# A graph-attention kernel: group 0's mask taken out of the periodic order, W2 loaded ahead of x, and new orders on all engines

### What does this kernel compute?

```python
def gat_layer(x, mask, W, a_src, a_dst, bias, concat):
    xl = (x @ W).reshape(B, N, H, F)
    asrc = jnp.einsum('bnhf,hf->bnh', xl, a_src)
    adst = jnp.einsum('bnhf,hf->bnh', xl, a_dst)
    e = jax.nn.leaky_relu(asrc[:, :, None, :] + adst[:, None, :, :], 0.2)
    e = jnp.where(mask[..., None], e, -1e9)
    attn = jax.nn.softmax(e, axis=1)
    out = jnp.einsum('bsdh,bshf->bdhf', attn, xl)
    return (concat over heads, or mean) + bias

mask = (adj > 0) | eye(N)
h = maximum(layernorm(x), 0)                                   # x: (64, 128, 256)
h = elu(gat_layer(h, mask, W1, att_src1, att_dst1, b1, True))  # W1: (256, 512), 4 heads
h = gat_layer(h, mask, W2, att_src2, att_dst2, b2, False)      # W2: (512, 256), 1 head
out = x + h
```

### Which lines change?

Three things.

1. The mask of group 0 leaves the periodic order: VectorE makes it at a place of its own, ahead of graph 0's hT_lo, and SP turns it at t == 2, ahead of the first small store to a_scr (graph 1's, at t = 5). The other groups' masks stay periodic.
2. The first loads of SP: W2 and the attention vectors of layer 2 stand ahead of x's second group. Loads of x for later groups move up in SP's order (group g at t = 4g - 15, with the store to a_scr of graph b at t = b + 4; before, 4g - 20 and b - 14).
3. Each engine has another order of its pieces in a step and other offsets; so have the pieces done once. No instruction is added, removed or resized.

```diff
-        FIRST, LAST = -29, 69
+        FIRST, LAST = -26, 88
...
             load_adj(0)
-            load_x(1)
             for side, a in enumerate((att_src2, att_dst2)):
                 sp.dma_start(a2_all[:, side], a.rearrange("a o -> (a o)").partition_broadcast(128))\
                   .then_inc(S["w2_in"], 16)
             sp.dma_start(w2[:, :, 0:DO], W2.rearrange("(h f) o -> f h o", h=H)).then_inc(S["w2_in"], 16)
+            load_x(1)
...
# SP, in the body
-                if t % G == 0 and group((t + 20) // G):
-                    g = (t + 20) // G
-                    if g >= 2:
-                        load_x(g)
...
-                if t % G == 0 and group((t + 12) // G):
-                    g = (t + 12) // G
+                if t % G == 2 and group((t - 6) // G) and (t - 6) // G > 0:
+                    g = (t - 6) // G
                     wait(sp, "mask_ready", g + 1)
                     wait(sp, "zpre2_ready", G * (g - MS + 1))
                     wait(sp, "zpre_ready", G * (g - MS + 1) - 1)
                     sp.dma_start(maskT[:, g % MS], neg_mask[:, g % 2].rearrange("p c n -> p (c n)"), transpose=True)\
                       .then_inc(S[f"maskT_in{g % 2}"], 16)
...
+                if t == 2:
+                    wait(sp, "mask_ready", 1)
+                    sp.dma_start(maskT[:, 0], neg_mask[:, 0].rearrange("p c n -> p (c n)"), transpose=True).then_inc(S["maskT_in0"], 16)
+                if t % G == 1 and group((t + 15) // G):
+                    g = (t + 15) // G
+                    if g >= 2:
+                        load_x(g)
...
# VectorE, in the body
+                if t == -14:
+                    dve.wait_ge(S["ident_ready"], 3)
+                    wait(dve, "adj_in0", 16)
+                    dve.scalar_tensor_tensor(out=neg_mask[:, 0], in0=adj_raw[:, 0], scalar=0.0,
+                                             in1=off_diag_neg[:, :].unsqueeze(1).to_broadcast([128, G, N]),
+                                             op0=ALU.is_le, op1=ALU.mult).then_inc(S["mask_ready"], 1)
...
-                if t % G == 1 and group((t + 19) // G):
-                    g = (t + 19) // G
-                    if g == 0:
-                        dve.wait_ge(S["ident_ready"], 3)
+                if t % G == 0 and group((t + 12) // G) and (t + 12) // G > 0:
+                    g = (t + 12) // G
                     wait(dve, f"adj_in{g % 2}", 16 * (g // 2 + 1))
                     wait(dve, f"maskT_in{g % 2}", 16 * (g // 2))
...
```

More of the change, by code:

```diff
@@ L156, in body @@
             def body(t):
-                b = t - 6
+                if t % G == 3 and group((t - 19) // G) and (t - 19) // G < NG - 1:
+                    g = (t - 19) // G
+                    wait(sp, f"col2_out{g % 2}", 16 * (g // 2 + 1))
+                    wait(sp, "zpre2_ready", G * (g - 1))
+                    sp.dma_start(arow2[:, g % 2], a2_scr[g].rearrange("s a -> (s a)").partition_broadcast(128))\
+                      .then_inc(S[f"row2_in{g % 2}"], 16)
+                if t % G == 2 and group((t - 6) // G) and (t - 6) // G > 0:
+                    g = (t - 6) // G
+                    wait(sp, "mask_ready", g + 1)
+                    wait(sp, "zpre2_ready", G * (g - MS + 1))
+                    wait(sp, "zpre_ready", G * (g - MS + 1) - 1)
+                    sp.dma_start(maskT[:, g % MS], neg_mask[:, g % 2].rearrange("p c n -> p (c n)"), transpose=True)\
+                      .then_inc(S[f"maskT_in{g % 2}"], 16)
+                b = t - 25
                 if graph(b):
@@ L160, in body @@
                     sp.dma_start(out[b], result[:, b % 4]).then_inc(S[f"stored{b % 4}"], 16)
-                b = t + 12
+                if t % G == 2 and group((t - 2) // G):
+                    g = (t - 2) // G
+                    if g >= 1:
+                        wait(sp, "mask_ready", g - 1)
+                        load_adj(g)
+                if t % G == 2 and group((t - 18) // G) and (t - 18) // G < NG - 1:
+                    g = (t - 18) // G
+                    wait(sp, "cols2_ready", g + 1)
+                    sp.dma_start(a2_scr[g], cols2[:, g % 2]).then_inc(S[f"col2_out{g % 2}"], 16)
+                b = t - 6
                 if graph(b) and b > 0:
@@ L166, in body @@
                       .then_inc(S[f"arow_in{b % 4}"], 16)
[L167 to L171, removed]
-                if t % G == 0 and group((t + 20) // G):
-                    g = (t + 20) // G
-                    if g >= 2:
-                        load_x(g)
[L176 to L182, removed]
+                b = t - 4
                 if graph(b) and b > 0:
@@ L264, in body @@
             def body(t):
[L265 to L274, removed]
+                if t == -9:
+                    w2_products()
+                if t == -5:
+                    w2_low()
+                if t % G == 1 and group((t - 5) // G) and (t - 5) // G < NG - 1:
+                    g = (t - 5) // G
                     wait(pool, "xl2_ready", G * (g + 1))
@@ L278, in body @@
                 b = t + 2
+                if graph(b):
+                    q = b % 2
+                    wait(pool, "rden_ready", b + 1)
+                    wait(pool, "turn_done", b - 1)
+                    pool.tensor_tensor(slots(prob[:, q]), slots(e[:, q]), rden[:, q].unsqueeze(2).to_broadcast([128, 4, 128]), ALU.mult)\
+                        .then_inc(S["prob_ready"], 1)
+                b = t - 7
                 if graph(b) and b < NB - G:
@@ L302, in body @@
                         .then_inc(S["zpre_ready"], 1)
[L303 to L308, removed]
+                if t == -10:
+                    w1_low()
+                b = t
                 if graph(b):
                     q = b % 2
[L311 to L314, removed]
+                    wait(pool, "h1T_ready", b + 1)
+                    wait(pool, "h1T_hi_ready", b + 1)
+                    wait(pool, "xl2_done", b - 1)
+                    pool.tensor_tensor(h1T_lo[:, q], h1T[:, q], h1T_hi[:, q].bitcast(fp32), ALU.subtract)\
+                        .then_inc(S["h1T_lo_ready"], 1)
+                if t % G == 2 and group((t + 10) // G):
+                    g = (t + 10) // G
+                    layernorm_scale(g)
             constants()
@@ L340, in body @@
                        .then_inc(S["hn_ready0"], 1)
[L341 to L358, removed]
+                b = t - 3
                 if graph(b):
@@ L368, in body @@
                                    bias=xl2[:, g % 3, c, DO + 1:DO + 2], alpha=SLOPE).then_inc(S["z2_ready"], 1)
[L369 to L385, removed]
+                b = t + 9
                 if graph(b):
@@ L452, in body @@
             def body(t):
-                if t == -24:
+                if t == -19:
                     w1_attention()
-                b = t + 21
+                if t == -8:
+                    w2_column_sums()
+                b = t + 6
+                if graph(b):
+                    q = b % 2
+                    wait(pe, "prob_ready", b + 1)
+                    wait(pe, "probT_ready", b)
+                    for a in range(4):
+                        its = slice(a * 128, (a + 1) * 128)
+                        mm = nc.tensor.transpose(p_turn[:, its], prob[:, q, its], ident[:, :])
+                    mm.then_inc(S["turn_done"], 1)
@@ new lines, in body @@
+                if t == 64:
+                    pe.wait_ge(S["diag2_ready2"], 1)
+                    wait(pe, "z2_ready", 61)
+                    nc.tensor.matmul(p_xl[:, 0, 0:128], ident_bf[:, :], maskT[:, (NG - 1) % MS, G - 2, :], start=True, stop=False)
+                    nc.tensor.matmul(p_xl[:, 0, 0:128], ones[:, :], hn[:, 0, 0:128], start=False, stop=True)\
+                      .then_inc(S["score2_done2"], 1)
+                b = t + 5
+                if graph(b):
+                    q = b % 2
+                    wait(pe, "probT_ready", b + 1)
+                    wait(pe, "h1T_hi_ready", b)
+                    for h in range(H):
+                        mm = nc.tensor.matmul(p_o1[:, h * 128:(h + 1) * 128],
+                                              xl[:, b % XS, h // HALF, (h % HALF) * F:(h % HALF + 1) * F],
+                                              probT[:, q, h * 128:(h + 1) * 128], start=True, stop=True)
+                    mm.then_inc(S["o1_done"], 1)
@@ new lines, in body @@
+                b = t + 4
+                if graph(b):
+                    q = b % 2
+                    if b == 0:
+                        pe.wait_ge(S["w2_lo_ready"], 1)
+                    wait(pe, "h1T_hi_ready", b + 1)
+                    wait(pe, "xl2_ready", b)
+                    for h in range(H):
+                        for n, w in enumerate((w2_hi, w2_lo)):
+                            nc.tensor.matmul(p_xl2[:, 0:YW], h1T_hi[:, q, h * 128:(h + 1) * 128], w[:, h, :],
+                                             start=(h == 0 and n == 0), stop=False)
@@ new lines, in body @@
```

(147 more changed lines are left out.)

357 lines of the change are left out of this document (104 added, 253 removed).

### What did one profiled run look like?

The page is one execution under the profiler, slowest core; times in us unless marked ns, Lnnn a source line. Parts: engine busy times, 40 slices in busy tenths (PEclk is TensorE's granted clock), DMA queues, the critical chain, the costliest instruction groups (busy, mean ns, idle before and its releaser), DMA issues.

```text
span 357.0 us, 10501 instructions
## 1 busy us (share of the span) xinstructions
PE 338.6 (95%) x2671; PEld 325.5 (91%) x2671; DVE 320.0 (90%) x990; ACT 331.4 (93%) x1237; POOL 300.6 (84%) x312
## 2 busy tenths in 40 slices
PE   3878899999999999999999999999999999998985
PEld 3867899999999999999999999999999999987873
DVE  2588899989999999999999999999999999977886
ACT  3489999999999999999999999999999999999752
POOL 2639889999989989898989989898989999898640
PEclk9999999999999999999999999999999999999999
DMA  7457444726476455736475564556465343441223
GB/s 200 138 141 164 114 116 103 160 71 165 104 180 133 98 174 106 172 85 189 121 176 134 123 148 121 139 134 163 121 173 140 112 103 109 90 128 59 52 80 125
DMA packets 59148, 46.08 MB, mean 129 GB/s; under 512 B 22856, under 2 KB 49104, under 8 KB 59088
## 3 DMA queue, kind: packets, MB, share of 16 engines
q1 hardware_dynamic: 59072, 45.40, 50.9%
q10 hardware_dynamic: 16, 0.00, 0.0%
HBM read 34.74 MB, written 8.55 MB: 121 GB/s over the span
## 4 chain that ended last, share of the span: by engine, by line
PE 69%; ACT 9%; issue 6%; POOL 6%; DVE 6%; DMA 3%; SPq 1%; DVEq 0%; POOLq 0%; ACTq 0%
PE p_xl L482 13%; PE p_o L552 12%; PE p_xl L465 7%; PE p_xl L523 6%; PE p_xl L502 6%; PE p_turn L563 6%; PE p_o L490 6%; POOL zpre L300 4%; PE p_hT L571 3%; PE p_xl L468 3%; PE p_xl L505 3%; ACT z L396 3%; ACT e L406 2%; PE p_o L545 2%; DVE h1T_hi L652 1%
## 5 line engine op out<-in xcount | busy, mean ns | idle before, releaser
L406 ACT ACTIVATE e<-z,minus_top 128x128 f32<-128x128 f32 x256 | 113.4, 615 | 0.0
L271 POOL TENSOR_TENSOR h1T_lo<-h1T,h1T_hi 128x512 fp32r<-128x512 f32 x64 | 82.0, 1281 | 18.6 <-ACT z L367 8.3
L396 ACT ACTIVATE z<-zpre,xl 128x128 f32<-128x128 f32 x256 | 95.1, 608 | 0.8 <-POOL zpre L300 0.4
L300 POOL TENSOR_TENSOR zpre<-arow,maskT 128x512 f32<-128x512 f32 x63 | 90.4, 1435 | 3.3 <-DMA arow<-a_scr 2.8
L406 ACT ACTIVATION_READ_ACCUMULATOR e<-z,minus_top 128x1 f32 x256 | 89.1, 415 | 0.0
L313 POOL TENSOR_TENSOR prob<-e,rden 128x512 f32<-128x512 f32 x64 | 67.2, 1050 | 6.2 <-DVE rden L628 6.2
L552 PE MATMUL p_o<-probT,xl 128*128 128x128 f32 x512 | 68.4, 276 | 1.0 <-DVE h1T_hi L652 1.0
L482 PE MATMUL p_xl<-w_hi,h1T_hi 128*128 128x258 f32 x256 | 64.8, 286 | 0.5 <-DVE xl L716 0.5
L482 PE MATMUL p_xl<-w_lo,h1T_hi 128*128 128x258 f32 x256 | 64.0, 282 | 0.0
L552 PEld LDWEIGHTS p_o<-probT,xl 128*128 128x128 f32 x512 | 62.1, 191 | 1.7 <-ACT probT L357 1.2
L636 DVE SCALAR_TENSOR_TENSOR h1T<-elu_exp,p_o 128x512 f32<-128x512 f32 x64 | 43.5, 679 | 12.6 <-ACT elu_exp L417 11.2
(11 more groups left out here) (103 smaller groups left out, 956.1 us busy)
## 6 DMA issues: line engine op xcount, KB each, us to landing
arow<-a_scr SPq DMA_DIRECT2D x78, 256.0 KB, 4.1
out_dram<-result SPq DMA_DIRECT2D x64, 128.0 KB, 3.5
xs<-in_x_dram SPq DMA_DIRECT2D x15, 512.0 KB, 6.0
adj_raw<-in_adj_dram SPq DMA_DIRECT2D x16, 256.0 KB, 4.6
a_scr<-xl SPq DMA_DIRECT2D x63, 2.0 KB, 3.1
arow<-in_L_gnn_W_dram SPq DMA_DIRECT2D x2, 256.0 KB, 3.2
w<-in_L_gnn_W_dram SPq DMA_DIRECT2D x1, 512.0 KB, 7.3
xs<-in_x_dram SPq DMA_DIRECT2D x1, 384.0 KB, 5.4
```

The costliest lines, as they stand in the source:

```text
L271: pool.tensor_tensor(h1T_lo[:, q], h1T[:, q], h1T_hi[:, q].bitcast(fp32), ALU.subtract)\
L300: pool.tensor_tensor(slots(zpre[:, q]), arow[:, b % 4].rearrange("p (s a) -> p a s", a=4), maskT[:, g % MS, c].unsqueeze(1).to_broadcast([ ...
L396: last = act.activation(z[:, q, its], zpre[:, q, its], ACT.Prelu, bias=xl[:, b % XS, 1, FEAT + a:FEAT + a + 1], alpha=SLOPE)
L406: last = act.activation(e[:, q, its], z[:, q, its], ACT.Exp, bias=minus_top[:, q, a:a + 1], accum_out=den[:, q, a:a + 1])
```

### What were the times without the change?

| | before |
|---|---|
| time, median of 3 runs (lowest to highest) | 359.13 us (358.18 to 359.31) |
| profiled execution: its time, its span | 358.82 us, 357.0 us |
| TensorE: busy, share of the span | 338.6 us, 95% |
| ScalarE (ACT) | 331.4 us, 93% |
| VectorE (DVE) | 320.0 us, 90% |
| GpSimd (POOL) | 300.6 us, 84% |
| granted TensorE clock | 1.0 throughout |
| DMA | 46.08 MB, mean 129 GB/s |

### What happened to the run time?

The edit cost 0.51% of the run time.

| | before | changed |
|---|---|---|
| median of 6 runs each (lowest to highest) | 359.50 us (358.18 to 359.84) | 361.35 us (360.79 to 362.47) |
| ratio, 95% interval | | 1.0051 [1.0028, 1.0074] |
| profiled execution: its time, its span | 358.82, 357.0 us | 360.79, 359.0 us |

The kernel became slower by 1.85 us where 357.3 us was forecast. Two more measurements of the changed kernel, on two chips, gave 1.0164 [1.012, 1.0207] and 1.0073 [1.0044, 1.0103], with single runs from 359.94 to 366.93 us: it also spreads more than the kernel before. Ratios compare fast runs alone; two of the ten runs of the third measurement (365.93 and 366.10 us) were in a slower state and count in no ratio.

The account below looks back on a forecast made before the run. ScalarE was taken as the limit in the middle, at 5.06 us a graph, unchanged. From 359.1 us, 1.8 came off at the start and 0 at the tail, giving 357.3 us, range 353.8 to 360.4.

Parts of the forecast that it names:

- The change takes no instruction out of the period: Middle of the span: 64 graphs cost what they cost before, 5.06 us each, so no gain or loss there.
- The rival that led to the other side: Middle: a new periodic order leaves ScalarE waiting 0.05 us per graph, 3.2 us in all, giving 360.5; slower had chance 0.24.
- The new order keeps the distances between stages: Tail after the last graph's scores: distances stay the same within one step, counted as 0 with 2 us either way.
- The start gains 1.8 us: Start: graph 1's row issued about 1.4 us or more earlier and W2's load 1.5 to 2 us; gain taken as 1.8.
- The second weight split on GpSimd: Start: it now stands ahead of graph 1's sum and may eat some of the gain; no size given.
- Three more loads of x: Start, SP's queue: they stand ahead of the mask's transpose, named as counting against the gain; no size given.

Follow-up runs that it names:

- Two edits of the large loads: Changed kernel with x's later loads 12 steps later: 365.57 us (362.62 with layer 2's row ahead); with row ahead, x and adjacency loads two and one steps later: 361.08 us.

### Why was the prediction wrong?

**The main cause: layer 2's row of scores lost its slack, and ScalarE its full middle.** The kernel went from 359.50 to 361.35 us where 357.3 was forecast. The changed order of SP puts the small store of a group's layer-2 scores behind the mask's transpose, a result store and the adjacency load. In groups 0 to 12 the broadcast load that follows that store went out 6 to 9.6 us after GpSimd began to copy the scores, instead of 1.6 to 3.8, and 3.4 to 6.3 us ahead of its use, instead of 5.6 to 7.8. A late issue or a slow trip of the store then holds up GpSimd's layer-2 sum, the layer-1 sum behind it and ScalarE: GpSimd waited 3.1, 3.1 and 2.9 us in three or four places, and the changed kernel lost 1.44, 2.23 and 1.17 us between graph 3 and graph 63 in its three profiled executions. With only that store and load moved ahead again, GpSimd had no such wait and the loss was -0.02 and 0.08 us in two profiled executions. On one chip the time fell with that edit from 364.98 to 360.89 us, more than these waits account for.

In the slower of these executions not all of the 2.23 us is the row's: 0.76 us came before the first such wait. The rest, and the whole in the other two, is 1.2 to 1.5 us and goes with the waits for the row.

In the first profiled execution the account adds up to its 2.0 us over the kernel before (spans of 359.00 and 356.95 us): -0.54 at graph 3, +1.44 in the middle, -0.04 up to the last result, +1.18 behind the last result, whose store landed 2.99 us after it instead of 1.81. That last part did not come back in the other two executions of the changed kernel. A lower granted clock is not the cause: two of the four runs of the slow second measurement had it full and took 365.65 and 366.93 us.

**The change takes no instruction out of the period, so 64 graphs cost what they cost before, and it can win only ahead of that or behind it: the step that failed.** It put the middle at nothing. The rate of the undisturbed middle is the same, 411 matmuls in 50 us. (By 2671 matmuls for 64 graphs that is 5.08 us for a graph and not the 5.06 that was worked out; and as TensorE and ScalarE both show 50.00 us busy in 50, the rows do not say which of them is the limit. Nothing hangs on either.) But an equal count of work says nothing of how much room a wait has, and the middle cost 1.44 us. The rival that led to the other side looked for a price in each graph (0.05 us, 3.2 us in all, 360.5 us); what came were a few stalls of 0.3 to 0.85 us. The direction of that rival was right, its form was not.

**The new order keeps the distances between stages, so the tail counts 0: near enough for the tail, not worked out for the queue.** In the first profiled execution it is 22.90 us before and 22.87 after from graph 63's exponentials to the last result. In the other two it was 0.83 and 0.12 us more, where the last result waited 1.30 and 0.60 us for the store of an earlier result to land. All this lies within the 2 us either way that were allowed for the tail. The distances were not worked out for SP's queue, where two small pieces moved within one step took the store from 0.2 us after the copy's start to 2.0 to 6.0 us after it.

**The start gains 1.8 us, as graph 1's row and W2 come earlier: right in its mechanism at graph 1, too large, and it did not last.** In the first profiled execution graph 1's row was issued 1.78 us earlier (20.84 instead of 22.62; 1.4 or more was forecast). It landed 1.24 us earlier (25.05 instead of 26.29), as its trip was longer, and its sum and scores began 1.24 and 1.21 us earlier. W2's scaling began 1.13 us earlier, not 1.5 to 2, a size for which no row was named. By graph 3's exponentials 0.54 us was left, as graph 4's sum waited 0.68 us for its row and ScalarE 0.53. In the other two executions the row was issued at 22.57 and 21.71, and at graph 3 the start was 2.01 us behind and 0.16 us ahead. The term of 1.8 us was thus mis-sized. With W2 loaded and group 0's mask turned at their new places in the kernel before, that kernel took 359.75 us against 359.27, no difference: graph 0's prob began at 32.04 (32.15 before), behind W2's low part (2.40 us) and graph 2's sum, whose row landed no earlier.

**The second weight split on GpSimd (W2's low part) now stands ahead of graph 1's sum and may eat some of the gain: nearly nothing.** In the first profiled execution it ended at 25.12 us, 0.07 after the row had landed. In the other two executions the row landed after it.

**Three more loads of x stand ahead of the transpose of group 0's mask: named as a danger, and not shown to be what cost the time.** They filled a stretch in which the DMA engines were nearly idle before (5% busy from 16 to 20 us in the kernel before, 76% after), and the transpose took from 12.17 to 19.18 us to land; that is still 6 us before graph 1's sum. With x's later groups issued twelve steps later the kernel was slower (365.57 us against 362.60 on the same chip), and GpSimd waited 4.22 us for graph 2's row, and 3.29 with layer 2's row ahead as well, instead of 1.1 to 1.9.

The Trainium skill, in "DMA: Bandwidth & Descriptors" under "Anatomy of one DMA — SWDGE (gpsimd) path", says that DMA engines do not wait on semaphores and that the wait is done by the sequencer ahead of the issue. The trace agrees for SP, which issues by another path: with layer 2's row ahead, the load waited from 102.83 (the end of the transpose's issue) to 104.92 us for its store, and the result store and all behind it were issued only after it.

What stays open. With layer 2's store and load moved ahead, the kernel still takes 0.18 to 0.43% more than the kernel before. In the two profiled executions this lies at the start (0.87 and 0.09 us at graph 3) and in the landing of the last store (0.93 and 0.20 us). The start of the changed kernel swung from -0.54 to +2.01 us in executions that issue the same things in the same order, and what swings is not known. Over the eight profiled executions of the changed kernel and its variants, W2 landed at 12.90 to 14.39 us and graph 1's scores were stored at 17.93 to 19.77, mostly later where W2 landed later; ScalarE's new place for graph 2's hn, behind W2's scaling, was not tried. Two edits of the large loads did not remove the rest.

### What carries over to other kernels?

When an order is changed, compare for each transfer the time from its issue to its first use, and not only the work of the engines: a small store with a dependent load behind it belongs ahead of anything long in its queue. A limiting engine that shows no wait does not tell how thin the slack is: in the kernel before, group 10's row of layer 2 landed 0.49 us ahead of its use. Find which transfer has least before you spend it. And look at more than one execution, since a thin slack shows as a spread (359.9 to 366.9 us here) before it shows as a mean; and look at where in the span two executions differ before you put the difference down to an edit.

### What did the runs show of the hardware?

The issue of one DMA on SP's queue takes 0.3 to 0.6 us mostly and 1.2 us for the mask's transpose, but now and then much longer, in both kernels and on several kinds. In the first profile of the changed kernel four of fifteen periodic transposes took 2.7 to 3.4 us, in its second none, and in the kernel before two of sixteen took 2.4 and 2.6 and two result stores 2.2 and 2.3. A 2 KB store was followed by its dependent load 1.4 to 3.5 us after its issue in the kernel before and up to 5.8 us after it (store at 3.76, load at 9.60) in the changed one.
